# New orders of all stages in the loop over 16 groups, with the fp32r products of TensorE in three runs a group instead of six

**Trace summary.** How to read it: one execution, slowest core, us unless ns; L and a number is a source line. 1 busy time by engine, 2 the same in 40 slices (tenths; PEclk the granted TensorE clock), 3 DMA queues, 4 the chain that set the end, 5 groups by cost and what they waited for, 6 DMA issues and landing times.

```text
span 365.9 us, 9493 instructions; the slowest of 8 cores (362.7 to 365.9 us)
## 1 busy us (share of the span) xinstructions
PE 347.4 (95%) x2809; PEld 295.2 (81%) x2809; DVE 293.1 (80%) x1417; ACT 303.0 (83%) x761; POOL 229.6 (63%) x368
## 2 busy tenths in 40 slices
PE   8899989999999999999999999899989998999994
PEld 3576868999999999988999998889774447668994
DVE  7479889899899999998999999988585446447766
ACT  2278988899999999999999999985879965567774
POOL 5237898879888878979788896889620003700132
PEclk9989999999999999999999999999999999999999
DMA  3868675262654634636346354300005000000001
GB/s 93 206 147 224 157 179 141 66 166 46 158 128 114 168 87 118 157 83 166 90 116 146 108 126 97 77 2 2 3 2 229 0 0 2 0 3 1 0 2 57
DMA packets 20132, 33.53 MB, mean 92 GB/s; under 512 B 4209, under 2 KB 5618, under 8 KB 19954
## 3 DMA queue, kind: packets, MB, share of 16 engines
q1 hardware_dynamic: 19586, 32.22, 34.9%
q10 hardware_dynamic: 496, 0.72, 0.8%
HBM read 11.43 MB, written 0.52 MB: 33 GB/s over the span
## 4 chain that ended last, share of the span: by engine, by line
PE 82%; ACT 6%; DVE 5%; issue 3%; DMA 1%; POOL 1%; SPq 1%; POOLq 0%; DVEq 0%; ACTq 0%
PE bank L1235 19%; PE bank L1262 11%; PE bank L1336 9%; PE bank L1271 8%; PE bank L655 8%; PE bank L873 6%; PE bank L1303 5%; PE bank L1375 4%; PE bank L889 3%; PE bank L95 3%; PE bank L1288 3%; PE bank L1285 2%; ACT work_a L1469 1%; PE bank L1286 1%; DMA k_head<-k_parts 1%
## 5 line engine op out<-in xcount | busy, mean ns | idle before, releaser
L1477 ACT ACTIVATE work_a<-work_a 128x128 f32<-128x128 f32 x256 | 81.8, 403 | 1.8 <-DVE work_a L1642 1.8
L1642 DVE CUSTOM_DVE_ANT_0 work_a<-bank,mask 128x128 f32<-128x128 f32 x256 | 58.2, 287 | 4.2 <-issue 4.1
L1262 PE MATMUL bank<-w_l,work_a 128*128 128x128 f32 x384 | 53.6, 278 | 0.0
L1262 PEld LDWEIGHTS bank<-w_l,work_a 128*128 128x128 f32 x384 | 49.3, 191 | 1.2 <-ACT work_a L1438 0.2
L1336 PE MATMUL bank<-k_head,q_pairs 128*128 128x256 f32 x256 | 44.2, 297 | 3.3 <-issue 1.9
L1432 ACT ACTIVATE probs_hi<-bank 128x512 f16<-128x512 f32 x64 | 38.5, 602 | 8.7 <-PE bank L1271 8.5
L1564 DVE SCALAR_TENSOR_TENSOR probs_lo<-bank,probs_hi 128x512 f16<-128x512 f32 x64 | 43.6, 681 | 1.1 <-ACT probs_hi L1432 1.0
L1336 PEld LDWEIGHTS bank<-k_head,q_pairs 128*128 128x128 f32 x256 | 36.0, 191 | 6.5 <-issue 4.1
L1271 PE MATMUL bank<-ident,work_a 128*128 128x128 f32 x256 | 39.2, 276 | 2.0 <-DVE probs_lo L1564 1.2
L1271 PEld LDWEIGHTS bank<-ident,work_a 128*128 128x128 f32 x256 | 30.0, 141 | 6.3 <-issue 2.6
L1740 POOL TENSOR_TENSOR work_a<-work_a,neg_half_wide 128x4 f32<-128x4 f32 (+1 forms) x34 | 33.2, 978 | 2.7
(11 more groups left out here) (200 smaller groups left out, 1008.3 us busy)
## 6 DMA issues: line engine op xcount, KB each, us to landing
k_head<-k_parts SPq DMA_DIRECT2D x64, 128.0 KB, 2.4
q_pairs<-q_parts SPq DMA_DIRECT2D x62, 128.0 KB, 2.3
work_a<-in_xt SPq DMA_DIRECT2D x16, 256.0 KB, 3.4
work_a<-in_x SPq DMA_DIRECT2D x16, 256.0 KB, 3.2
k_head<-k_parts SPq DMA_DIRECT2D x60, 64.0 KB, 2.0
lstm_w<-in_lstm_w SPq DMA_DIRECT2D x1, 2048.0 KB, 8.2
out<-fin SPq DMA_DIRECT2D x2, 192.0 KB, 1.9
k_head<-k_parts ACTq DMA_DIRECT2D x4, 64.0 KB, 2.9
```

The costliest lines, as they stand in the source:

```text
L1262: mm = pe.matmul(z_bank(y)[:, b * D:(b + 1) * D], agg3[:, b % 2, k * N:(k + 1) * N], w_l1[:, k, :], start=(k == 0), stop=(k == 2))
L1477: e = act.activation(scores[:, b % 2, cols], scores[:, b % 2, cols], ACT.Exp, bias=neg_max[:, b % 2, h:h + 1], scale=-1.0)
L1642: op = dve.tensor_tensor_reduce(scores[:, b % 2, cols], (S0, S1)[b % 2][:, cols], mask[:], -1.0, 3.0e38, ALU.add, ALU.min, neg_max[:, b % ...
```

**Starting point.**

| what | value |
|---|---|
| time, median of 3 executions | 368.37 us (366.39 to 368.79) |
| the profiled execution's own time | 367.59 us |
| its span on the slowest core (core 4) | 365.9 us |
| spans of the eight cores | 362.7 to 365.9 us |
| busy: TensorE, weight loads | 347.4 us (95%), 295.2 us (81%) |
| busy: VectorE, ScalarE, GpSimd | 293.1 (80%), 303.0 (83%), 229.6 us (63%) |
| share of the chain that ended last | TensorE 82%, ScalarE 6%, VectorE 5% |

**Reference program.**

```python
x = _layernorm(x + graph_attention(x, W, adj))                  # 4 heads, masked softmax
x = _layernorm(x + neighbour_mix(x, W3, adj, bias))             # three adjacency parts, three weights
x = _layernorm(x + mlp_with_batchnorm(A_hat @ x))               # batch statistics over all 64 x 128 tokens
x = _layernorm(x + graph_conv_and_lstm(x))                      # last layer
# x is (64, 128, 128); adj is (128, 128), all fp32
```

**Change tried.** All four engines get new fill, TURN and drain tables; one group of clock-keeping dummy products moves from ahead of attend 0 to ahead of transpose 0. In a turn of TensorE the runs of fp32r products (queries, keys, scores, aggregate, hidden with nothing else between them) go from six to three. Scores of the next group's first two batches now stand at the end of the turn. The instructions are the same ones.

```diff
-        CLOCK_GAPS = {("values", 0): (YB, 14), ("queries", 1): (YB, 4), ("attend", 0): (ZB, 4), ("anorm_t", 0): (ZB, 5),
+        CLOCK_GAPS = {("values", 0): (YB, 14), ("queries", 1): (YB, 4), ("transpose", 0): (ZB, 4), ("anorm_t", 0): (ZB, 5),
                       ("transpose", 3): (YB, 5), ("transpose", 5): (YB, 5)}
         TURN_PE = (
-            ("queries", 1), ("scores", 0), ("transpose", -1), ("aggregate", -9), ("scores", 1), ("attend", -2),
-            ("scores", 2), ("keys", 1), ("mix", -9), ("transpose", 0), ("attend", -1), ("scores", 3),
-            ("aggregate", -8), ("hidden", -4), ("transpose", 1), ("aggregate", -7), ("mix", -8), ("values", 1),
-            ("attend", 0), ("aggregate", -6), ("transpose", 2), ("mix", -7), ("neighbours", -3), ("attend", 1),
+            ("queries", 1), ("aggregate", -9), ("keys", 1), ("scores", 2), ("attend", -2), ("transpose", 0),
+            ("mix", -9), ("aggregate", -8), ("scores", 3), ("hidden", -4), ("aggregate", -7), ("attend", -1),
+            ("transpose", 1), ("values", 1), ("mix", -8), ("attend", 0), ("mix", -7), ("transpose", 2),
+            ("aggregate", -6), ("scores", 4), ("scores", 5), ("neighbours", -3), ("attend", 1), ("transpose", 3),
             ("mix", -6))
         TURN_ACT = (
-            ("q_full", 1), ("probs_high", -1), ("sums_out", -9), ("exp", 0), ("q_high", 1), ("x1_high_0", -2),
-            ("k_high", 1), ("probs_high", 0), ("x1_high_1", -2), ("exp", 1), ("sums_out", -8),
-            ("hidden_out_0", -4), ("hidden_out_1", -4), ("probs_high", 1), ("sums_out", -7), ("exp", 2),
-            ("x2_apply", -3), ("sums_out", -6), ("v_first", 1), ("probs_high", 2), ("exp", 3), ("v_second", 1),
-            ("agg_high", -3))
+            ("probs_high", 0), ("exp", 1), ("sums_out", -8), ("hidden_out_0", -4), ("hidden_out_1", -4), ("exp", 2),
+            ("probs_high", 1), ("sums_out", -7), ("v_first", 1), ("x2_apply", -3), ("probs_high", 2), ("exp", 3),
+            ("sums_out", -6), ("agg_high", -3), ("v_second", 1), ("probs_high", 3), ("exp", 4), ("sums_out", -5),
+            ("x1_high_0", -1), ("x1_high_1", -1), ("q_high", 2), ("k_high", 2), ("q_full", 2))
```

More of the change, by code:

```diff
@@ new lines, in build @@
+            ("probs_high", 1), ("sums_out", -7), ("v_first", 1), ("x2_apply", -3), ("probs_high", 2), ("exp", 3),
+            ("sums_out", -6), ("agg_high", -3), ("v_second", 1), ("probs_high", 3), ("exp", 4), ("sums_out", -5),
+            ("x1_high_0", -1), ("x1_high_1", -1), ("q_high", 2), ("k_high", 2), ("q_full", 2))
+        TURN_DVE = (
+            ("agg_low", -4), ("hidden_stats_1", -5), ("attention_scale", -3), ("attention_out", -3),
+            ("probs_low", -1), ("max", 1), ("attention_scale", -2), ("k_low", 1), ("attention_out", -2),
+            ("second_sum", -3), ("probs_low", 0), ("max", 2), ("x2_stats", -3), ("x2_moments", -3),
+            ("attention_scale", -1), ("attention_out", -1), ("max", 3), ("probs_low", 1), ("attention_scale", 0),
+            ("v_left", 1), ("x1_stats", -1), ("attention_out", 0), ("probs_low", 2), ("x1_moments", -1),
+            ("hidden_stats_0", -4), ("max", 4))
@@ L370, in build @@
         TURN_POOL = (
-            ("v_third", 0), ("x1_low_0", -2), ("q_low", 1), ("x1_low_1", -2), ("xt_high", 2), ("x2_rstd", -3),
+            ("x1_low_0", -2), ("x1_low_1", -2), ("xt_high", 2), ("v_third", 0), ("q_low", 1), ("x2_rstd", -3),
             ("first_sum", -1), ("xt_low", 2), ("x1_biased", -2), ("x1_rstd", -1), ("x1_apply", -1))
@@ L376, in build @@
         FILL_PE = (
[L377 to L391, removed]
@@ L392, in build @@
-            ("hidden", 0), ("aggregate", 9), ("transpose", 17), ("scores", 19), ("mix", 8), ("attend", 16),
-            ("mix", 9), ("aggregate", 10), ("values", 5), ("transpose", 18), ("attend", 17), ("neighbours", 1),
-            ("mix", 10))
-        FILL_ACT = (
[L396 to L411, removed]
@@ L412, in build @@
-        FILL_DVE = (
[L413 to L421, removed]
-            ("attention_scale", 7), ("attention_out", 7), ("max", 10), ("probs_low", 8), ("x1_stats", 1),
[L423 to L426, removed]
-            ("attention_scale", 11), ("attention_out", 11), ("max", 15), ("probs_low", 13),
-            ("attention_scale", 12), ("v_left", 4), ("attention_out", 12), ("x1_stats", 2), ("probs_low", 14),
-            ("x1_moments", 2), ("attention_scale", 13), ("max", 16), ("attention_out", 13), ("agg_low", 0),
-            ("probs_low", 15), ("max", 17), ("attention_scale", 14), ("attention_out", 14), ("probs_low", 16),
-            ("k_low", 5), ("second_sum", 1), ("attention_scale", 15), ("attention_out", 15), ("x2_stats", 1),
-            ("max", 18), ("x2_moments", 1), ("max", 19), ("attention_scale", 16), ("probs_low", 17),
-            ("attention_out", 16), ("x1_stats", 3), ("x1_moments", 3), ("hidden_stats_1", 0), ("v_left", 5),
-            ("attention_scale", 17), ("attention_out", 17), ("probs_low", 18))
@@ L435, in build @@
-        FILL_POOL = (
-            ("xt_high", 1), ("xt_low", 1), ("split_adjacency", 0), ("q_low", 1), ("degree_power", 0),
-            ("xt_high", 2), ("v_third", 0), ("xt_low", 2), ("v_third", 1), ("q_low", 2), ("xt_high", 3),
-            ("late_split", 0), ("first_sum", 0), ("xt_low", 3), ("x1_rstd", 0), ("x1_apply", 0), ("xt_high", 4),
-            ("x1_low_0", 0), ("q_low", 3), ("xt_low", 4), ("first_sum", 1), ("x1_low_1", 0), ("v_third", 2),
[4 rows of a table removed]
+            ("keys", 0), ("queries", 0), ("values", 0), ("keys", 1), ("scores", 0), ("scores", 1), ("queries", 1),
@@ new lines, in build @@
+            ("scores", 2), ("transpose", 0), ("anorm_t", 0), ("values", 1), ("transpose", 1), ("attend", 0),
+            ("row_bias", 0), ("scores", 3), ("transpose", 2), ("attend", 1), ("scores", 4), ("queries", 2),
+            ("keys", 2), ("transpose", 3), ("attend", 2), ("values", 2), ("scores", 5), ("transpose", 4),
+            ("attend", 3), ("scores", 6), ("transpose", 5), ("keys", 3), ("attend", 4), ("queries", 3), ("scores", 7),
+            ("transpose", 6), ("scores", 8), ("attend", 5), ("transpose", 7), ("attend", 6), ("aggregate", 0),
@@ new lines, in build @@
+            ("scores", 9), ("scores", 10), ("aggregate", 1), ("attend", 7), ("transpose", 8), ("values", 3),
+            ("scores", 11), ("keys", 4), ("transpose", 9), ("mix", 0), ("attend", 8), ("queries", 4),
+            ("aggregate", 2), ("transpose", 10), ("attend", 9), ("scores", 12), ("scores", 13), ("aggregate", 3),
+            ("mix", 1), ("transpose", 11), ("attend", 10), ("mix", 2), ("mix", 3), ("values", 4), ("transpose", 12),
+            ("aggregate", 4), ("scores", 14), ("attend", 11), ("scores", 15), ("aggregate", 5), ("transpose", 13),
@@ new lines, in build @@
+            ("mix", 4), ("scores", 16), ("aggregate", 6), ("mix", 5), ("attend", 12), ("transpose", 14), ("mix", 6),
+            ("neighbours", 0), ("queries", 5), ("aggregate", 7), ("scores", 17), ("attend", 13), ("transpose", 15),
+            ("keys", 5), ("scores", 18), ("mix", 7), ("attend", 14), ("hidden", 0), ("aggregate", 8),
+            ("transpose", 16), ("scores", 19), ("attend", 15), ("mix", 8), ("scores", 20), ("transpose", 17),
+            ("aggregate", 9), ("attend", 16), ("values", 5), ("scores", 21), ("aggregate", 10), ("transpose", 18),
@@ new lines, in build @@
+            ("neighbours", 1), ("mix", 9), ("mix", 10), ("attend", 17), ("transpose", 19))
+        FILL_ACT = (
+            ("k_high", 0), ("weights_high", 0), ("lay_keys", 0), ("q_high", 0), ("lay_queries", 0), ("v_first", 0),
+            ("v_second", 0), ("k_high", 1), ("exp", 0), ("q_high", 1), ("q_full", 1), ("probs_high", 0), ("exp", 1),
+            ("probs_high", 1), ("exp", 2), ("v_first", 1), ("v_second", 1), ("probs_high", 2), ("exp", 3),
+            ("q_high", 2), ("k_high", 2), ("q_full", 2), ("probs_high", 3), ("exp", 4), ("probs_high", 4), ("exp", 5),
+            ("v_first", 2), ("probs_high", 5), ("exp", 6), ("q_full", 3), ("k_high", 3), ("q_high", 3),
+            ("probs_high", 6), ("exp", 7), ("x1_high_0", 0), ("v_second", 2), ("probs_high", 7), ("sums_out", 0),
+            ("exp", 8), ("x1_high_1", 0), ("sums_out", 1), ("probs_high", 8), ("exp", 9), ("v_first", 3),
+            ("k_high", 4), ("probs_high", 9), ("exp", 10), ("q_high", 4), ("v_second", 3), ("sums_out", 2),
+            ("probs_high", 10), ("exp", 11), ("x1_high_0", 1), ("sums_out", 3), ("q_full", 4), ("probs_high", 11),
+            ("exp", 12), ("exp", 13), ("x1_high_1", 1), ("probs_high", 12), ("sums_out", 4), ("v_first", 4),
+            ("sums_out", 5), ("probs_high", 13), ("exp", 14), ("sums_out", 6), ("x2_apply", 0), ("exp", 15),
+            ("probs_high", 14), ("v_second", 4), ("agg_high", 0), ("sums_out", 7), ("q_full", 5), ("q_high", 5),
+            ("probs_high", 15), ("k_high", 5), ("x1_high_0", 2), ("exp", 16), ("x1_high_1", 2), ("hidden_out_0", 0),
```

(115 more changed lines are left out.)

6 lines of the change are left out of this document (removed), and 33 rows, old and new, of tables (DRAIN_ACT, DRAIN_DVE, DRAIN_POOL, FILL_POOL).

**After the run.** The changed kernel takes 407.5 us (median of 4, 406.9 to 410.0) against 367.5 us for the kernel before (366.4 to 368.8). The ratio is 1.11, with a 95% interval of 1.103 to 1.117: 40 us slower. The profiled execution took 407.96 us, with a span of 406.2 us on its slowest core.

A forecast was written before the change was run, and what follows sets the result against it. TensorE was taken to bound the steady turns; 0.19 us saved a turn over some 15 groups' worth gives 2.9 us, less 0.4 us given back, so -2.5 us: 365.9 us, range 362.8 to 369.2 us.

The forecast's parts named there:

- TensorE bounds the steady turns, at 40.00 of 40 us: Steady turns, 100 to 140 us: TensorE busy 40.00 of 40 us at full clock, ScalarE 39.16 and VectorE 38.33 close behind.
- Entering a run of fp32r products: TensorE's turn: entry costs 0.09 us after a mix, net 0.01 us after transposes; 0.38 us becomes 0.19 us, saving 0.19 us.
- An entry after attend: TensorE's turn: taken to cost as much as one after a mix, 0.09 us, with no row showing it.
- Against it, 0.4 us: Whole kernel: 0.4 us given back for late exponentials or copies of loaded engines and for new fill and drain orders.
- The fill and drain orders could win or lose a microsecond: Fill and drain: the new orders could win or lose a microsecond, set against the gain of 2.9 us.
- The strongest way to be slower: Turns: ScalarE copy or VectorE score maximum late, 0.5 us in each of 15; about 373 us; slower by over 1%: 0.12.
- Clock: none was priced: Steady turns: TensorE was read as at full clock from 100 to 140 us; the sum has no clock term.

**Why the prediction was wrong.**

The main cause of the 40 us: the new orders call for the first scores of a group before that group's queries and keys can be laid out. The layout is the set of twelve copies inside the core's memory that arrange queries and keys for the scores. They are issued one after the other in 7.7 us, and with the work before and after them 12.7 us pass from the queries product to the scores; the new turn has only 11.4 us of other work for TensorE in between, where the old one had 15.6 us. TensorE's idle time ahead of scores grew from 3.3 to 33.3 us, and in all of these waits after the first the scores start 0.1 us after the last copy has landed. Moving the two early scores behind neighbours and attend alone brought the time from 407.5 to 394.0 us. In the new fill four such waits had taken 12.7 us; putting the old fill orders back as well brought the time to 377.5 us. The two edits together take away 30 of the 40 us, the second by undoing a part of the change.

Step by step:

- *TensorE bounds the steady turns, at 40.00 of 40 us.* Right for the kernel before. It was read as if it would stay so: it said that no wait came last from 100 to 140 us, not how near one was. In the turns of the old kernel the last copy of a layout landed only 0.1 to 1.6 us before the scores that need it started, and some turns after 140 us already idled up to 0.6 us for it. The new order took 4.2 us of distance away.
- *Entering a run of fp32r products costs 0.09 us after a mix and 0.01 us after transposes, and a turn has three such entries fewer, which gives 0.19 us a turn.* The cost of a run's first product was read rightly (0.31 against 0.23 us in the changed kernel), but not what it nets. The 0.08 us that transposes give back ahead of fp32r, a mix gives back too: it takes 0.59 us there and 0.67 us ahead of fp32 products. So an entry after a mix costs 0.01 us and not 0.09 us. An entry after attend does cost 0.08 us, as was assumed without a row, but a mix behind attend pays the same 0.08 us (0.75 against 0.67 us). By these rows it is not the number of runs that counts, but which stages stand behind attend. A turn of the changed kernel less its wait comes to 14.7 us against 14.82 us, 0.13 us where 0.19 us had been put, and that is near in part by luck. It would be some 2 us over the kernel, and the wait is fifteen times that. With the early scores moved back and the old fill, a turn without any wait took 14.84 us, no less than before.
- *Against it, 0.4 us for late work of ScalarE and VectorE and the new fill and drain.* This is the step that failed. The term had no row for the copies that lay out queries and keys, which SyncE issues and which appear in no busy time of the five engines. The wait that it should have held is 30.0 us of TensorE's idle time ahead of scores.
- *The fill and drain orders could win or lose a microsecond.* With the early scores already moved, putting the old fill orders back took 16.5 us off the time (394.0 to 377.5 us).
- *The strongest way to be slower: a copy of ScalarE or a maximum of VectorE late by 0.5 us a turn, 373 us.* The right shape, a wait once a turn, but the wrong engine and size: it is the layout, 1.2 to 2.4 us in the turns and 3.4 to 4.4 us at places in fill and drain. With the early scores later, ScalarE and VectorE did more work in the same 80 us, so they had not been the limit.
- *Clock: none was priced.* After some of the waits the granted clock falls to 0.50, and TensorE's busy time grows by 9.6 us. With idle products in the waits the clock was 0.99 again and the time fell by 6.6 us, to 400.9 us. So at least about a sixth of the loss is half clock that the waits bring on; the idle products lengthened some turns that had run at full clock, so it may be more.

Two expectations failed on the way. Leaving out four of the twelve copies was to bring about 377 us and brought 392.2 us: the queue then waits for the low queries of GpSimd, a second path of nearly the same length, so the way from the high queries to the scores became 0.2 us shorter and not 2.5 us. With the same copies left out of the old orders the kernel took 365.5 us, a ratio of 1.07 between the two, so this pair does not tell a late layout from ScalarE and VectorE being too full; moving the scores does. And a closed loop, in which late scores delay neighbours, these ScalarE's copies and so the next layout, was to give 382 to 390 us once neighbours stand first; it gave 397.3 us, as distance alone would.

Open is the rest of 10.2 us above the kernel before. Its idle time at scores (6.1 us more than before) and TensorE's busy time (3.4 us more) come near to it, but the new drain and the new orders of the other engines in the turn were not undone one by one. Not run either was an earlier place for the high queries in ScalarE's table: in the changed kernel ScalarE takes them up some 1.7 us after their product is done (150.7 to 152.47 us), which is more than the wait of 1.16 us in that turn. So how much of the loss this alone would have removed stays open.

**What to carry to other kernels.**

When an order of work is changed, take each producer and consumer that are joined by copies, and set the time from one to the other in the new order against the time that the copies take, issues and landing included: here 11.4 us against 12.7 us. An engine that is 100% busy hides how little slack such a pair has (0.1 to 1.6 us here); the spare time is in the queue's rows and the landing of the last copy, not in the busy shares. A gain of 0.1 to 0.2 us a turn is worth taking only where all such distances stay above what they need.

**What the runs showed of the hardware.**

- Twelve copies of 64 to 128 KB within the core's own memory take 7.7 us to issue on SyncE's queue, about 0.6 us each, while a single one lands in 2.0 to 2.4 us (medians). The last one of a layout landed 2.3 to 4.1 us after its issue in the kernel before, and up to 4.3 us in the kernel with the early scores moved back and the old fill. The Trainium skill, page "DMA: Bandwidth & Descriptors", section "Issuing engines are not separate DMA queues", calls the time to initiate a DMA "usually small relative to the DMA itself". For a string of such copies this case measures otherwise: the issues are 7.7 us of the 9.5 us from the first issue to the scores, and the measurement decides here.
- A wait of 1.81 us in a turn was followed by half clock for about four microseconds; waits of 1.16 to 1.98 us in the four turns before it were not (the granted clock was 1.00 from 100 to 180 us). So the length of one wait alone does not tell whether the clock falls.
- The first 128x128 by 512-column product of a run of fp32r takes 0.08 to 0.09 us longer than the next (0.31 to 0.32 against 0.23 us). The fp32 stage ahead of it is 0.08 us shorter in return: four transposes take 0.35 us instead of 0.43 us, a mix of six products 0.59 us instead of 0.67 us. So the two nearly cancel. Straight behind attend (fp16 with bf16) both kinds take longer: four products of scores 0.56 against 0.48 us, a mix 0.75 against 0.67 us.
